# Row loads of a grouped expert layer: one of two waits ahead of each load taken out

## The diff under test

The loads of SyncE no longer wait for the result of the group four before; the wait for the transposes of the group eight before, which frees the buffer, stays. The constant goes with it.

```diff
@@ -59,7 +59,6 @@
 NACT = 3
 NXN = 4
 SURE = CAP // P
-AHEAD = 4
 LAG = 3
 N_MADE = 30
 N_PREP = 3 * 2 + 4 + 9
@@ -467,8 +466,6 @@
                         tiles = sp.value_load(fill[m][0:1, n // E:n // E + 1], min_val=1, max_val=NT)
                         sp.wait_ge(landed, tiles + m * NT)
                         sp.sem_inc(held, 1)
-                    if n >= AHEAD:
-                        sp.wait_ge(q.y_ready, n - AHEAD + 1)
                     if n >= XG:
                         sp.wait_ge(q.turned, n - XG + 1)
                     if n < STATIC:
```

## The program it belongs to

```
x = x + 0.5 * moe(layernorm(x))
x = x + recurrent(layernorm(x))
x = x + 0.5 * moe(layernorm(x))

def moe(x):                          # 4096 tokens
    probs = softmax(x @ Wr.T)
    scores, experts = top_k(probs, 2)
    for e in range(8):
        idx = the first 1280 tokens that chose e
        y_e = gelu(x[idx] @ W1[e] + b1[e]) @ W2[e] + b2[e]     # 128 -> 512 -> 128
        y[idx] += y_e * w[idx]
        tokens over 1280: y = ffn(x, fw1, fb1, fw2, fb2)
```

## Baseline

| | us |
|---|---|
| median of 3 runs | 567.11 |
| profiled execution, its own time | 569.43 |
| profiled execution, span | 567.6 |
| PE busy | 443.0 (78%) |
| DVE busy | 324.0 (57%) |
| ACT busy | 279.5 (49%) |
| POOL busy | 263.8 (46%) |
| mean granted TensorE clock | 0.923 |

### One profiled run, no edit

The page is one execution under the profiler, slowest core; times in us unless marked ns, Lnnn a source line. Parts: engine busy times, 40 slices in busy tenths (PEclk is TensorE's granted clock), DMA queues, the critical chain, the costliest instruction groups (busy, mean ns, idle before and its releaser), DMA issues.

```text
span 567.6 us, 8981 instructions
## 1 busy us (share of the span) xinstructions
PE 443.0 (78%) x2811; PEld 365.5 (64%) x2818; DVE 324.0 (57%) x984; ACT 279.5 (49%) x572; POOL 263.8 (46%) x309
## 2 busy tenths in 40 slices
PE   0680699999889999999999948721989998999900
PEld 0580699999888844555445528610988998999800
DVE  4466366433243329999999988765336333252372
ACT  2661244444455398888888775710434443444300
POOL 4047777777350316543300000376777672525474
PEclk9999999999999999999999985655899999999965
DMA  9995244435642201110100000012243456544352
GB/s 263 299 353 195 88 126 126 126 90 121 193 125 81 57 20 38 28 32 24 28 2 0 0 0 2 24 53 73 94 127 107 117 156 180 168 122 108 111 138 74
DMA packets 75234, 57.71 MB, mean 102 GB/s; under 512 B 8496, under 2 KB 67760, under 8 KB 75056
## 3 DMA queue, kind: packets, MB, share of 16 engines
q1 hardware_dynamic: 47408, 30.86, 18.2%
q0 software_dynamic: 8192, 16.79, 10.5%
q10 hardware_dynamic: 19584, 9.44, 5.6%
HBM read 30.46 MB, written 26.61 MB: 101 GB/s over the span
## 4 chain that ended last, share of the span: by engine, by line
PE 36%; DVE 25%; POOL 13%; DMA 12%; issue 10%; ACT 3%; POOLq 1%; SPq 0%; DVEq 0%; ACTq 0%
PE bank L1349 15%; POOL slot_rows L566 9%; DMA total<-slot_rows 5%; DMA seed<-slot_rows 4%; PE bank L1337 4%; PE bank L1338 4%; PE bank L1339 4%; DVE x_res L1121 3%; PE bank L1319 2%; DVE stats L846 2%; POOL sig_i L582 2%; DVE scan L1188 2%; PE bank L1427 2%; PE bank L1333 2%; ACT xn_rows L662 1%
## 5 line engine op out<-in xcount | busy, mean ns | idle before, releaser
L582 POOL DMA_INDIRECT yg<-slot_rows,back x64 | 63.7, 996 | 85.1 <-DVE x_res L1121 66.1
L1072 DVE TENSOR_TENSOR y_rot<-bank,r_sb 128x256 f32<-128x256 f32 x64 | 27.1, 424 | 126.2 <-PE bank L1349 126.2
L734 ACT ACTIVATE fgt<-bank,p_sb 128x256 f32<-128x256 f32 x128 | 50.3, 475 | 98.0 <-PE bank L1339 98.0
L566 POOL DMA_INDIRECT slot_rows<-xn_rows,sure x40 | 39.0, 975 | 125.0 <-DVE sure L932 112.9
L734 ACT ACTIVATE cand<-bank,p_sb 128x256 f32<-128x256 f32 x128 | 50.3, 474 | 64.8 <-PE bank L1339 64.8
L1337 PE MATMUL bank<-x_hi,w_hi 128*128 128x256 f32 x256 | 79.4, 310 | 3.3 <-DVE x_lo L1048 3.3
L1339 PE MATMUL bank<-x_hi,w_lo 128*128 128x256 f32 x256 | 73.5, 287 | 0.0
L1338 PE MATMUL bank<-x_lo,w_hi 128*128 128x256 f32 x256 | 73.5, 287 | 0.0
L1349 PE MATMUL bank<-w_two,cand 128*128 128x128 f32 x512 | 62.3, 275 | 0.0
L1349 PE MATMUL bank<-w_two,fgt 128*128 128x128 f32 x512 | 62.3, 275 | 0.0
L1349 PEld LDWEIGHTS bank<-w_two,cand 128*128 128x128 f32 x512 | 59.9, 192 | 0.1
(11 more groups left out here) (257 smaller groups left out, 875.1 us busy)
## 6 DMA issues: line engine op xcount, KB each, us to landing
slot_rows<-y_rot ACTq DMA_DIRECT2D x72, 128.0 KB, 2.7
slot_rows<-zeros SPq DMA_DIRECT2D x2, 2560.0 KB, 15.6
total<-slot_rows SPq DMA_DIRECT2D x39, 128.0 KB, 2.2
seed<-slot_rows SPq DMA_DIRECT2D x33, 128.0 KB, 2.3
x_res<-x SPq DMA_DIRECT2D x4, 512.0 KB, 6.3
w_two<-w_ffn SPq DMA_DIRECT2D x8, 256.0 KB, 9.7
out<-x_res SPq DMA_DIRECT2D x8, 256.0 KB, 2.3
slot_rows<-zeros SPq DMA_DIRECT2D x1, 1408.0 KB, 14.9
```

Of the source, the lines that this page charges most:

```text
L566: po.indirect_dma_start(out=slot_rows, out_offset=bass.IndirectOffsetOnAxis(ap=idx[:, i:i + 1], axis=0), in_=xn_all[i // TB][:, i % TB, :] ...
L582: po.indirect_dma_start(out=dst[:, t, :], out_offset=None, in_=slot_rows[0:NST * P, :], in_offset=bass.IndirectOffsetOnAxis(ap=back[:, k, ...
L734: ac.activation(hT[s][:, c, :], ps_h[s][c], ACT.Gelu, bias=bias).then_inc(q.gelu_done, 1)
L1072: dv.tensor_tensor(y_sb[s], ps_y[s], bias.unsqueeze(1).to_broadcast([P, GT, D]), ALU.add).then_inc(q.y_ready, 1)
```

## Timing with the edit

The edit saved 1.6% of the run time.

| | before | after |
|---|---|---|
| median of 6 runs, us | 567.85 (566.56 to 570.89) | 558.84 (557.49 to 559.5) |
| ratio | | 0.9836, 95% interval 0.9811 to 0.986 |
| profiled execution, its own time | 569.43 | 558.68 |
| profiled execution, span | 567.6 | 556.8 |
| mean granted TensorE clock | 0.923 | 0.919 |

The kernel is 9.0 us faster by the medians. The two profiled executions stand 10.75 us apart, since that of before lies 1.6 us above its median; what follows reads the traces, and their parts are good to some 2 us. Lines after the constant have moved: transposes L1319 to L1316, up matmuls L1337 to L1334, down matmuls L1349 to L1346, the load L479 to L476.

The account below looks back on a forecast made before the run. TensorE was taken to bound the two expert stages; its idle time for loads, 11.0 + 6.9 = 17.9 us, was to come back by about two thirds, 12 us: 567.1 - 12 = 555, predicted 555.5 us, range 550 to 563.

Parts of the forecast that it names:

- A load that lands late: Two expert stages: a row load released by the result four groups back makes two groups take 8.00 us instead of 6.82.
- The waits of both stages: TensorE's idle time for loads in both expert stages, together 17.9 us, claimed to lie all on the path.
- The first term of the sum: First expert stage: TensorE sat idle 7.2 + 3.8 = 11.0 us before the transposes for loads.
- The second term: Second expert stage, after its start: TensorE sat idle 4.5 + 2.4 = 6.9 us for loads.
- About two thirds of the 17.9 us: Share of TensorE's idle time for loads in both expert stages that was to come back, 12 us.
- waits that turn into waits for VectorE: Where VectorE plans or joins rows between two groups, it delays the next group's operands, so part of the gain is lost.
- The way to the other side: Bursts of eight loads share queues with scatter and stores, first lands some 2 us later: 571 us; chance 0.04 slower by over 1%.

## Looking back

### Why the prediction was right, and where its sum was off

The main cause is the one that was named: a row load could not start before the result of the group four before was ready, and then TensorE had 2.9 us of work left, while loads took up to 4.0 us. Without that wait the kernel takes 558.84 us instead of 567.85, ratio 0.9836 (0.9811 to 0.986), and no wait of TensorE for a load is left from 62 to 200 and from 424 to 535 us, where the trace of before lists 9.9 us of waits that the change could remove. That the late start is the cause is shown by moving it: with the wait for the result of the group three before the kernel takes 831.9 us, four before 567.9, with a start 0.45 us earlier than that 562.7, five before 557.8, and without it 558.8. All of the gain is there with one group more. The waits follow the same rule one by one: TensorE waits for the load's time less the slack. With 2.9 us of slack a load of 3.83 us was waited for 0.95 us and one of 5.07 us 2.17 us; with 3.35 us of slack a load of 4.98 us 1.62 us.

Point by point:

- A load that lands late costs 1.2 us in two groups (8.00 instead of 6.82), and without the wait it lands in time: right. The groups now follow each other at 3.42 and 3.44 us.
- The waits of both stages were said to lie on the path that sets the time: right as far as it was tried. With the wait taken out in the second stage alone, 4.9 of the 9.0 us came. For the first stage the trace shows it: GpSimd begins the second scatter 5.6 us sooner.
- The first term of the sum, 7.2 + 3.8 = 11.0 us of idle time in the first stage, was mis-sized and is the step that failed. It came from the view of the transposes' line, which adds up the idle time of both of TensorE's queues, here 4.7 us of the matmuls (PE) and 6.3 us of the weight loads (PEld), and the two stand still together. The view of TensorE's waits has 3.1 + 1.6 = 4.7 us for the same stretch. The second term, 6.9 us, was from that view, and 1.7 us of it was the wait for the first load behind the scatters, which the change leaves. So the listed waits to be gained were 4.7 + 5.2 = 9.9 us, not 17.9. With some 0.2 us more for the longer transposes behind each of the twelve waits it is about 12.3 us, an estimate.
- About two thirds of the 17.9 us were to come back; the rest was left for the first load behind the scatters and for waits that turn into waits for VectorE. The first was right, 1.7 us. The second was not: it leaves some 4 us for VectorE, and the waits for it grew by 0.4 us, from 2.2 to 2.3 in the first stage and from 1.1 to 1.4 in the second; 0.6 us of waiting for ScalarE and 1.6 us of matmuls at a lower clock came as well. So of an estimated 12.3 us some 9.0 came back.
- A gain taken too large and a loss taken too large stood against each other, and that the time fell into the range of 550 to 563 owes part to this, which is luck. The forecast saving of 12 us was 3 us too large.
- The way to the other side, bursts of loads that slow each other and the first of them: the loads did get slower, 3.0 and 3.3 us as medians for 2.2 and 2.3, and 5.4 us at most. But the first load behind the scatters took 2.26 us for 2.14, and the stores 2.3 us for 2.7. A longer load cost nothing here, where four groups lie between its start and its use. With the wait put back for the group five before, which bounds the burst to five loads, the kernel took 557.79 us against 558.84: no cost or gain of the longer bursts that can be told from the noise.

The Trainium skill, DMA: Bandwidth & Descriptors, § Anatomy of one DMA — SWDGE (gpsimd) path, fits a DMA of that path by 2.0 us and its bytes over 436 GB/s; an estimate by it for 128 KB is 2.3 us. These loads are issued by SyncE and so are of another path, but the median of before, 2.2 to 2.3 us, agrees. The loads that made the difference were the ones above that.

Not settled is what made single loads last 3.5 to 4 us. Asking for the weights of the late groups (512 KB each) behind the row load of the same group instead of ahead of it changed nothing (ratio 1.0002, 0.9977 to 1.0027). That does not clear the weights: the row load of the next group then starts 2.3 us behind them, and one such load took 5.07 us.

### What to carry to other kernels

Count the slack of a prefetch in the consumer's time, from the event that releases the load to the instruction that needs it, and compare it with the longest load of the trace, not the median: here 2.9 us stood against a median of 2.3 and a longest of 4.0, and each wait was the load's time less the slack. Where a ring has more buffers than the release allows for, one step more can be enough; one step less here made the slack negative, a closed circle of 6.4 us for a group instead of 3.4. Take the idle time from one view and one queue: the idle time of matmuls and of weight loads is the same time. A change that only swaps the order of two transfers can hand a collision to the next one: look where each then stands before concluding that the transfer is harmless.

### What was not expected of the hardware

A wait of TensorE was followed by a fall of its clock. In the kernel after, TensorE has done what it has rows for sooner than the scatters are, and stands 2.64 us before the first load behind them (before: 1.66). Busy time from 418 to 424 us of the kernel after; the third number from the right is the granted clock (1.00 again from 424 to 440 us), then come the DMA share and GB/s:

```profile
418.00:424.00 6.00, 5.45 (x34) 5.45 (x35) 1.03 (x3) 1.68 (x4) 4.53 (x5) 0.72 0.79 231
```

The chain there, after:

```profile
418.55 0.44 PE bank L1316 x2
...
421.18 2.60 PE bank L1346 x16
```

From 418.55 us to the end of the down matmuls it took 5.23 us, where the same work took 1.86 + 1.80 = 3.66 us before, at a granted clock of 1.00: 1.6 us went to matmuls at the lower level of 1.2 instead of 2.4 GHz. With the loads started only 0.45 us earlier than before TensorE stood 2.29 us at the same place, and the clock stayed at 1.00; with the wait five groups back 1.50 us, also 1.00. With the wait taken out in the second stage only, and with the weights behind the row load, it stood 1.8 us in each, also at 1.00. So five traces have no fall at this place and one has; whether it happens in every run of the kernel after was not tried.

The length of the last wait alone does not decide it. In the slowest kernel, with the wait for the group three before, TensorE stood 2.7 to 3.0 us before most loads. Two of these waits, the second the shorter one, and then the work behind each:

```profile
94.22 0.44 PE L1319 MATMUL bank<-ident,seed 128*128 128x128 f32 x2 [2.90 <-DMA seed<-slot_rows]
...
100.68 0.69 PE L1319 MATMUL bank<-ident,seed 128*128 128x128 f32 x2 [2.83 <-DMA seed<-slot_rows]
```

```profile
94.22:97.80 3.58, 3.58 (x30) 3.44 (x30) 0.85 (x2) 1.57 (x4) 2.70 (x3) 1.00 0.17 55
100.68:103.50 2.82, 2.82 (x14) 2.82 (x15) 0.85 (x2) 0.75 (x2) 2.21 (x3) 0.51 0.22 73
```

Behind 2.90 us of waiting the clock stayed at 1.00, and behind 2.83 us it was 0.51. Such falls, often repeated, made most of the 85 us by which TensorE's busy time grew there, of 264 us in all.
